# Output projection with queries on the partitions, one product matrix for the FFN, and normalisation of 14 heads by GpSimd in the last head

**Profile.** How to read it: one execution, slowest core, us unless ns; L and a number is a source line. 1 busy time by engine, 2 the same in 40 slices (tenths; PEclk the granted TensorE clock), 3 DMA queues, 4 the chain that set the end, 5 groups by cost and what they waited for, 6 DMA issues and landing times. The chain is left out here.

```text
span 1927.4 us, 48312 instructions
## 1 busy us (share of the span) xinstructions
PE 1793.4 (93%) x18662; PEld 1141.4 (59%) x18662; DVE 1766.7 (92%) x2807; ACT 1615.7 (84%) x3186; POOL 455.6 (24%) x400
## 2 busy tenths in 40 slices
PE   3685899999999999999999999999999999999987
PEld 2452466666656666666656666666656666666664
DVE  7775899999999999999999999999999999999975
ACT  1364999999989999999989999999989999999861
POOL 3531222222122222222221212222222222221221
PEclk9897999999999999999999999999999999999998
DMA  6365000000002100000103000000112000000000
GB/s 214 118 187 185 21 7 26 7 26 7 21 30 78 39 6 27 7 26 7 32 27 98 14 7 22 6 28 6 40 38 86 7 26 7 27 7 6 2 22 18
DMA packets 46709, 75.46 MB, mean 39 GB/s; under 512 B 6576, under 2 KB 28336, under 8 KB 46480
## 3 DMA queue, kind: packets, MB, share of 16 engines
q1 hardware_dynamic: 46480, 72.38, 11.9%
HBM read 53.83 MB, written 18.53 MB: 38 GB/s over the span
## 5 line engine op out<-in xcount | busy, mean ns | idle before, releaser
L1052 ACT ACTIVATE prob<-s_ps 128x512 f32<-128x512 f32 x1632 | 984.0, 618 | 128.6 <-DVE s_ps L1167 101.0
L1178 DVE TENSOR_TENSOR prob_lo<-prob 128x1024 bf16<-128x1024 f32 (+1 forms) x816 | 868.0, 1069 | 43.9 <-ACT prob L1052 40.1
L1001 PE MATMUL o_ps<-values,prob 128*128 128x129 f16 x6528 | 788.6, 221 | 2.5 <-ACT o_sb L1058 0.3
L1040 ACT ACTIVATE seen<-a_ps 128x512 bf16<-128x512 f32 (+1 forms) x1264 | 760.2, 609 | 7.3 <-PE a_ps L960 6.2
L1003 PE MATMUL o_ps<-values,prob_lo 128*128 128x65 f16 x6528 | 745.1, 193 | 0.0
L1001 PEld LDWEIGHTS o_ps<-values,prob 128*128 128x128 bf16 x6528 | 605.4, 98 | 194.3 <-ACT o_sb L1058 8.8
L1003 PEld LDWEIGHTS o_ps<-values,prob_lo 128*128 128x128 bf16 x6528 | 588.6, 98 | 175.6 <-issue 0.8
L960 PE MATMUL a_ps<-k_seek,q_seek 128*128 128x512 f16 (+1 forms) x1664 | 614.1, 375 | 40.7 <-DVE negmax L1207 14.3
L1233 POOL TENSOR_TENSOR prob_lo<-prob 128x512 bf16<-128x512 f32 x272 | 338.0, 1243 | 1300.1 <-DVE prob_lo L1178 1298.0
L982 PE MATMUL s_ps<-q_hihi,k_hilo 128*128 128x512 f16 x1632 | 619.6, 380 | 1.9 <-ACT prob L1052 1.6
L983 PE MATMUL s_ps<-q_low,k_high 128*128 128x512 f16 x1632 | 618.7, 379 | 0.0
(11 more groups left out here) (122 smaller groups left out, 607.4 us busy)
## 6 DMA issues: line engine op xcount, KB each, us to landing
table<-bias_scr SPq DMA_DIRECT2D x16, 896.0 KB, 4.5
v_scr<-vst SPq DMA_DIRECT2D x13, 516.0 KB, 4.8
values<-v_scr SPq DMA_DIRECT2D x24, 258.0 KB, 2.8
k_scr<-parts SPq DMA_DIRECT2D x12, 512.0 KB, 3.3
k_hilo<-k_scr SPq DMA_DIRECT2D x48, 128.0 KB, 3.0
q_scr<-parts SPq DMA_DIRECT2D x8, 512.0 KB, 3.7
q_hihi<-q_scr SPq DMA_DIRECT2D x64, 64.0 KB, 2.2
ctxT<-in_ctxT SPq DMA_DIRECT2D x13, 256.0 KB, 7.1
```

The source lines that it names most:

```text
L1001: pe.matmul(acc, prob_hi[:, buf(h, s), rows, 1], values[:, t, :], start=(place == 0 and r % 2 == 0), stop=False, skip_group_check=True)
L1040: act.activation(to, a_ps[:, bank(u, i), 0:w], ACT.Copy).then_inc(s_copy, 1)
L1052: act.activation(prob[:, buf(h, s), :], s_ps[:, s % S_BUFS, :], ACT.Exp, scale=1.0 / SCALE).then_inc(s_exp, 1)
L1178: dve.tensor_tensor(prob_lo[:, bufs, :], prob[:, bufs, :], prob_hi[:, bufs, :, 1], ALU.subtract).then_inc(s_lo, 1)
```

**Timings so far.**

| | before |
|---|---|
| time, median of 3 | 1930.12 us (1928.5 to 1931.58) |
| profiled execution, its own time | 1929.15 us |
| its span | 1927.4 us |
| PE busy | 1793.4 us (93%) |
| DVE busy | 1766.7 us (92%) |
| ACT busy | 1615.7 us (84%) |
| POOL busy | 455.6 us (24%) |
| mean granted TensorE clock | 0.981 |

**Reference program.**

```python
x = x + xattn(layernorm(x), ctx, Wq, Wk, Wv, Wo, rel_pos_bias, mask)   # 1024 queries, 6404 keys, 16 heads of 64
h = layernorm(x) @ weight @ aux_weight1 @ aux_weight2                  # three 128 x 128 matrices
x = x + tanh(h + bias)
```

**Patch.**

`Ending` allocates the inputs of the last stage before `attend`, and the transfer engine issues their loads behind those of the last head. In the last head VectorE takes the reciprocals of 14 heads' sums, and GpSimd normalises their seven pairs at steps 42, 50, ... 90; the last pair is left to VectorE in `finish`. The transposed pair becomes the stationary operand of the projection, so that its result has queries on the partitions. `w[0] @ w[1] @ w[2]` is multiplied while the projection runs. The layer norm works in halves with its squares on GpSimd; the centred rows are transposed and multiplied unscaled, and the scale by row and the bias are applied by VectorE before the tanh.

```diff
+NORMALISE_AT = [TURN + 8 + 8 * e for e in range(HEADS // 2 - 1)]
...
             for h in range(1, HEADS):
                 load_head(h, h // REP if h % REP == 0 else None)
+            ending.load(sp, ins)
...
             def slot(h, s, more):      # VectorE
+                if h == HEADS - 1 and s == TURN + 4:
+                    dve.wait_ge(s_osum, unit(h - 1, 0) * 2 + 1)
+                    dve.reciprocal(den[:, :, 0:HEADS - 2], den[:, :, 0:HEADS - 2]).then_inc(s_recip, 1)
...
             def slot(h, s, more):      # GpSimd
                 if s == TILES + 3:
                     take_output(h, 0)
+                if h == HEADS - 1 and s in NORMALISE_AT:
+                    pool.wait_ge(s_recip, 1)
+                    normalise(pool, attn, den, NORMALISE_AT.index(s), s_norm)
...
+    def load(self, sp, ins):
+        sp.dma_start(self.ident[:, :], ins["ident"]).then_inc(self.s_in, 16)
+        sp.dma_start(self.wo[:, :, :], ins["wo"]).then_inc(self.s_in, 16)
+        sp.dma_start(self.w[:, :, :], ins["w"]).then_inc(self.s_in, 16)
+        sp.dma_start(self.x[:, :, :], ins["x"]).then_inc(self.s_in, 16)
+        sp.dma_start(self.bias[:, :], ins["bias"].to_broadcast([P, DM])).then_inc(self.s_in, 16)
...
             for e in range(NE + 1):    # TensorE, finish
                 if e < NE:
-                    pe.wait_ge((s_norm, s_norm2)[e % 2], e // 2 + 1)
+                    if e == NE - 1:
+                        pe.wait_ge(s_norm, 1)
...
+                if e == 0:
+                    pe.matmul(w_ps[:, 0, :], w[:, 1, :], w[:, 2, :], start=True, stop=True).then_inc(s_w, 1)
+                if e == 2:
+                    pe.wait_ge(s_wc, 1)
+                    pe.matmul(w_ps[:, 1, :], w[:, 0, :], w_tail[:, :], start=True, stop=True).then_inc(s_w, 1)
                 if e >= 1:
...
                     for half in range(2):
-                        mm = pe.matmul(acc[:, half, :], wo[:, e - 1, :],
-                                       attnT[:, (e - 1) % 2, half * 512:(half + 1) * 512],
-                                       start=(e == 1), stop=(e == NE))
-                    mm.then_inc(s_acc, 1)
+                        for q in range(4):
+                            mm = pe.matmul(acc[:, half, q * P:(q + 1) * P],
+                                           attnT[:, (e - 1) % 2, (half * 4 + q) * P:(half * 4 + q + 1) * P],
+                                           wo[:, e - 1, :], start=(e == 1 and q == 0), stop=(e == NE),
+                                           skip_group_check=True)
+                        mm.then_inc(s_acc, 1)
...
+            for half in range(2):      # TensorE, after the transposes of xc
+                pe.wait_ge(s_hT[half], 1)
+                for q in range(4):
+                    mm = pe.matmul(tr[:, 2 + half, q * P:(q + 1) * P],
+                                   hT[:, (half * 4 + q) * P:(half * 4 + q + 1) * P], w_all[:, :],
+                                   start=True, stop=True)
+                mm.then_inc(s_z, 1)
...
+                for q in range(4):     # VectorE: scale by row, bias
+                    r = half * 4 + q
+                    mm = dve.scalar_tensor_tensor(out=y[:, r, :], in0=tr[:, 2 + half, q * P:(q + 1) * P],
+                                                  scalar=st[:, 3, r:r + 1], in1=bias[:, :], op0=ALU.mult, op1=ALU.add)
...
+                act.activation(y[:, rows(half), :], y[:, rows(half), :], ACT.Tanh).then_inc(s_y, 1)
```

More of the change, by code:

```diff
@@ L203 @@
     POOL_AFTER[_f] = max((f for f, n in LOW if f not in POOL_STEPS and f + n < _s), default=None)
+NORMALISE_AT = [TURN + 8 + 8 * e for e in range(HEADS // 2 - 1)]
+assert NORMALISE_AT[-1] < STEPS - LAG
 def attention(nc, ins, out):
@@ L216, in attention @@
         project(nc, ins, scr, v_scale, keys)
+        ending = Ending(nc, outer)
         attn = outer.enter_context(nc.sbuf_tensor("attn", [P, ROWS // P, HEADS * D], F32))
         den = outer.enter_context(nc.sbuf_tensor("den", [P, ROWS // P, HEADS], F32))
-        attend(nc, ins, scr, v_scale, keys, attn, den)
-        finish(nc, ins, attn, den, out)
+        attend(nc, ins, scr, v_scale, keys, ending, attn, den)
+        finish(nc, ending, attn, den, out)
 class Keys:
@@ L735, in _, with attend @@
             mm.then_inc(s_ones, 1)
-def attend(nc, ins, scr, v_scale, keys, attn, den):
+def attend(nc, ins, scr, v_scale, keys, ending, attn, den):
     with ExitStack() as ctx:
@@ L797, in attend @@
         s_osum = sem("a_osum")
+        s_recip = sem("a_recip")
+        s_norm = sem("a_norm")
         prob_hi = prob[:, :, :].bitcast(BF16).rearrange("p s (n two) -> p s n two", two=2)
@@ L1248, in _, with __init__, sb, normalise @@
             take_output(HEADS - 1, 1)
-def finish(nc, ins, attn, den, out):
+class Ending:
+    def __init__(self, nc, ctx):
+        def sb(name, shape):
+            return ctx.enter_context(nc.sbuf_tensor(name, shape, F32))
+        self.x = sb("fx", [P, ROWS // P, DM])
+        self.ident = sb("fident", [P, P])
+        self.wo = sb("wo", [P, HEADS * D // P, DM])
+        self.w = sb("w", [DM, 3, DM])
+        self.bias = sb("bias", [P, DM])
+        self.s_in = ctx.enter_context(nc.semaphore("f_in"))
+    def load(self, sp, ins):
[4 more added lines that the diff above has]
+        sp.dma_start(self.bias[:, :], ins["bias"].to_broadcast([P, DM])).then_inc(self.s_in, 16)
+def normalise(eng, attn, den, e, done):
+    cols = attn[:, :, e * P:(e + 1) * P].rearrange("p r (h n) -> p r h n", h=2)
+    eng.tensor_tensor(cols, cols, den[:, :, 2 * e:2 * e + 2].unsqueeze(3).to_broadcast([P, ROWS // P, 2, D]),
+                      ALU.mult).then_inc(done, 1)
+def finish(nc, ending, attn, den, out):
     with ExitStack() as ctx:
@@ L1262, in finish @@
         NE = HEADS * D // P
-        x = sb("fx", [P, NB, DM], F32)
+        x, ident, wo, w, bias, s_in = ending.x, ending.ident, ending.wo, ending.w, ending.bias, ending.s_in
         x1 = sb("x1", [P, NB, DM], F32)
@@ L1268, in finish @@
         res = sb("res", [P, NB, DM], F32)
[L1269 to L1272, removed]
         attnT = sb("attnT", [P, 2, ROWS], F32)
-        hT = sb("hT", [DM, 5, ROWS], F32)
+        hT = sb("hT", [DM, ROWS], F32)
+        y = sb("fy", [P, NB, DM], F32)
+        w_tail = sb("w_tail", [DM, DM], F32)
+        w_all = sb("w_all", [DM, DM], F32)
         tr = ctx.enter_context(nc.psum_tensor("tr", [P, 4, 512], F32))
         acc = ctx.enter_context(nc.psum_tensor("acc", [P, 2, 512], F32))
-        s_in = sem("f_in")
+        w_ps = ctx.enter_context(nc.psum_tensor("w_ps", [P, 2, P], F32))
         s_den = sem("f_den")
         s_norm = sem("f_norm")
-        s_norm2 = sem("f_norm2")
         s_tr = sem("f_tr")
@@ L1286, in finish, with rows, blocks @@
         s_acc = sem("f_acc")
-        s_t = sem("f_t")
+        s_w = sem("f_w")
+        s_wc = sem("f_wc")
+        s_x1 = sem("f_x1")
+        s_ln = sem("f_ln")
+        s_xc = sem("f_xc")
+        s_sq = sem("f_sq")
+        s_sqrt = sem("f_sqrt")
+        s_hT = [sem("f_hT0"), sem("f_hT1")]
+        s_z = sem("f_z")
+        s_pre = sem("f_pre")
         s_y = sem("f_y")
[L1289 to L1292, removed]
         s_res = sem("f_res")
         s_out = sem("f_out")
-        block = ctx.enter_context(nc.Block())
[L1298 to L1305, removed]
+        mean, var, sd, rs = (st[:, i, :] for i in range(4))
+        def rows(half):
+            return slice(half * 4, half * 4 + 4)
+        def blocks(bank):
+            return bank.rearrange("p (q n) -> p q n", n=P)
+        block = ctx.enter_context(nc.Block())
         @block.gpsimd
         def _(pool):
-            pool.wait_ge(s_den, 1)
-            for e in range(1, NE, 2):
-                normalise(pool, e, s_norm2)
+            for half in range(2):
+                pool.wait_ge(s_xc, half + 1)
+                pool.tensor_tensor(sq[:, rows(half), :], xc[:, rows(half), :], xc[:, rows(half), :], ALU.mult
+                                   ).then_inc(s_sq, 1)
         @block.sync
         def _(sp):
[L1315 to L1319, removed]
             for half in range(2):
                 sp.wait_ge(s_res, half + 1)
-                sp.dma_start(out[:, half * 4:(half + 1) * 4, :], res[:, half * 4:(half + 1) * 4, :]
-                             ).then_inc(s_out, 16)
+                sp.dma_start(out[:, rows(half), :], res[:, rows(half), :]).then_inc(s_out, 16)
             sp.wait_ge(s_out, 32)
@@ L1349, in _ @@
+                        mm.then_inc(s_acc, 1)
             for half in range(2):
-                pe.wait_ge(s_t, half + 1)
+                pe.wait_ge(s_xc, half + 1)
                 for q in range(4):
-                    mm = pe.transpose(tr[:, half, q * P:(q + 1) * P],
-                                      hT[:, 0, (half * 4 + q) * P:(half * 4 + q + 1) * P], ident[:, :])
+                    mm = pe.transpose(tr[:, half, q * P:(q + 1) * P], xc[:, half * 4 + q, :], ident[:, :])
                 mm.then_inc(s_tr, 1)
```

(72 more changed lines are left out.)

**Forecast.** The prediction took TensorE to bound the projection loop, between a wait for loads and a chain without overlap. Savings of 6.2 + 1.1 + 11.2, some 18.5 us, less 1 us for added work, gave 1912.6 us, range 1908 to 1919.

**Effect.** Change in run time: -0.36%.

The changed kernel takes 1924.01 us (median of 8 runs, 1918.83 to 1925.27) against 1930.85 us for the kernel before (8 runs, 1925.22 to 1932.88); the ratio is 0.9964, 95% interval 0.9955 to 0.9974. That is 6.8 us; the forecast was 1912.6 us, 1908 to 1919, some 17.5 us less than the time on record for the kernel before.

What follows compares the result with a forecast made beforehand.

Steps and rivals of the forecast that it cites:

- the term for the added work: Last head: seven normalisations of about 2.4 us on GpSimd, which idles 50 of the last 80 us, add 1 us.
- TensorE's wait for five loads: After the attention: the 6.2 us wait goes, since the loads are issued during the heads.
- The projection loop: After the attention, bound by TensorE: about 21.5 us in place of 22.6, with two small weight products in it.
- eight products of 128 columns for a pair: Projection loop: they replace two of 512 columns and keep the pace of 1.72 us for one pair.
- the first sixteen transposes: Projection loop: nearer 2 us in place of 3.42, after a shorter idle.
- The chain behind the loop: Layer norm to output: 12.5 us in place of 23.7, 10 of work with halves overlapped and 2.5 of output transfer.
- The named other way: Last head and projection: normalisations stall TensorE 17 us, weight loads are exposed for 8 us, 1937 us; slower had chance 0.02.

**Why the prediction was wrong.**

**The main cause.** The last head grew from 87.7 to 97.8 us, and 8.2 of these 10.1 us went when the seven normalisations that had been put on GpSimd, an engine that idled, were left out: they held VectorE. In the head's second half six of them cost 5.7 us: with them left out that half took 38.08 us, as in the kernel before, in place of 43.80, and with fills of the same length (2.37 us), which read no SBUF, in their place it took 38.08 us too. So there it was not GpSimd's time and not its queue, but what a normalisation does beside VectorE and a fill does not. VectorE's low parts, which have two inputs in SBUF, took up to 2.93 us in place of 1.22; the last five of them that met a normalisation ended 1.1 us after it ended; and TensorE's products wait for them. These runs don't separate a normalisation's reading from its arithmetic. The Trainium skill names the reading, in "SBUF — State Buffer", section "Who interferes with whom": a VectorE instruction with two SBUF inputs contends with a GpSimd instruction that reads SBUF, not with one that only writes. The trace agrees, with up to 2.93 us beside a normalisation and at most 1.23 us beside a fill.

**At the turn of the head (its first half, 4.4 us).** Where the last head's second half of queries is prepared, VectorE is on the path itself: TensorE waits for the row of maxima that VectorE makes after its last search. The reciprocal of 14 heads' sums (0.85 us) stood ahead of that work, and the first normalisation held it for another 1.5 us (1.69 us for an instruction of 0.18). TensorE's wait grew from 1.6 to 3.8 us, after which the granted clock was 0.50 for some steps: the first scores behind the wait were 2.7 us late, counted from the last copy of the head before, those three steps later 4.4 us. With the normalisations left out and the reciprocal kept, 1.94 us remained; with fills in their place 2.69 us, for here a fill held the same instruction (1.27 us); with both moved behind the turn, nothing (49.64 against 49.63 us), though the loads were as early as in the changed kernel.

**The step that failed** is the term for the added work, seven normalisations on GpSimd beside the last head: "I take 1 us for that", where the head lost 10.1 us. The prediction named the mechanism (a late low part, or VectorE slowed by its neighbour) but gave no working for its size; the one number it set against the added work was GpSimd's idle time, 50 of 80 us. What was used up was VectorE's time: it was busy for 29.7 of 38.1 us in the second half, and for 39.1 of 43.8 us with as many instructions. The trace before had the size of a hold already, in the last stage, where both engines normalised at once:

```profile
L1304 DVE TENSOR_TENSOR attn<-attn,den 128x1024 f32<-128x1024 f32 x4 | 6.9, 1715 | 3.9 <-DMA bias<-in_bias 3.9
```

1.72 us in the mean, where VectorE alone, in the changed kernel, takes 1.23 us for the same instruction. In the second half the holds added 9.4 us to VectorE's busy time, 1.6 us for each normalisation, and 5.7 us of it came through to the end. VectorE had been idle for 8.4 us there and still was for 4.7 us, so the sum of its slack does not give the price. That a hold costs where TensorE waits for the very instruction that is held fits these sums, and is not tested by itself.

**The savings came, nearly as forecast.** TensorE's wait for five loads that were only issued after the attention was to go, 6.2 us: from the last copy of the sums to the first transpose it is 1.9 us after (1885.06 to 1886.97) and 8.0 before. The projection loop was to take 21.5 us in place of 22.6 and took 22.8: eight products of 128 columns for a pair take 1.79 us against 1.72 for two of 512, so the pace was right, but half of the gain in the first sixteen transposes did not come (3.42 us before, 2.67 after, near 2 forecast), and the first eight products took 2.70 us, for the granted clock was 0.50 from about 1888.2 to 1891.6 us. With the normalisations left out, replaced by fills or put behind the turn, the clock stayed at 1.00 in the loop, and the loop took 21.4 us, as forecast. The chain behind the loop (layer norm, FFN and output) was to take 12.5 us in place of 23.7, 10 of work and 2.5 of transfer, and took 13.7: the work was 11.1 us. The 10 us had not been split into terms; VectorE waited only 0.3 us in it for the second square from GpSimd, and the eight scale-and-bias instructions took 2.17 us in one row. Together 6.1 - 0.2 + 10.1 = 16.0 us in place of 18.5; less 10.1 us leaves 5.9, and 6.8 us were measured.

**The named other way** (1937 us: each normalisation stalls TensorE for its whole 2.4 us, 17 us in all, and the smaller products expose their weight loads for another 8 us) was half right: the normalisations cost 8.2 us, with the reciprocal 10.1; the smaller products did not expose their weight loads (1.79 us).

**What stays open.** The two profiled executions differ by only 4.0 us. 1.9 us of that lies ahead of the last head (its beginning at 1785.31 and 1787.23 us), where the order of instructions is the same. Without the normalisations the kernel gained 20.0 us, more than the 14 us that the last head and stage account for by the sums above; about 4 us of that lie ahead of the last head (1781.31 us), and 1.2 us in a last stage whose loop kept the full clock. With the reciprocal and the normalisations put behind the turn the last head began at 1783.70 us. What moves is the start, the first copy of a half head's sums lying between 261.9 and 265.8 us in the five executions, and the halves that wait for the keys of a new group, 54.2 to 56.2 us. One execution of each kernel was profiled, so whether this goes with the kernel or with the execution is not shown; the second half of the last head has its 38.08 us in three executions that began up to 4 us apart.

**What to carry to other kernels.**

An idle GpSimd is not free while VectorE runs near the critical path: before work is moved to it, see whether the VectorE instructions beside it have two inputs in SBUF, and price each GpSimd instruction as a hold of up to its own length on VectorE (here 1.6 us for 2.2 us in the mean), not against GpSimd's idle time. A chain that an engine already waits for (here the maxima after a search) should have nothing placed ahead of it or beside it; moving the reciprocal and the first normalisation back by eight steps gave the first half its 4.4 us back, for 1.5 us more in the second. A duration whose median stays while its maximum doubles, as the low parts' did here, is the mark to look for.

**What was not expected of the hardware.**

A GpSimd fill, which only writes, left the two-input low parts alone but held a one-input `tensor_scalar` at the turn: on four columns `negmax<-top` took 1.27 us beside a fill and 0.18 us without one. The Trainium skill has this in the same section of "SBUF — State Buffer", for `tensor_scalar` in a two-port mode; the run agrees for this shape, whose mode the trace doesn't show.

The granted clock fell after short waits: a wait of TensorE of 2.3 us (reciprocal kept, normalisations left out) was followed by a stretch at 0.57, one of 3.8 us by a stretch at 0.50, one of 1.6 us by none. A delay of 2.7 us at the turn so became one of 4.4. The length of the wait alone does not settle it: the wait of 1.9 us between the attention and the projection loop was followed by a stretch at 0.50 in the changed kernel and, at 1.9 to 2.0 us, by none with the normalisations left out, replaced by fills or put behind the turn.
